# Placing moved into the next attention, normalisations re-spaced, image loads issued by SyncE

**Profiler page.** How to read it: one execution, slowest core, us unless ns; L and a number is a source line. 1 busy time by engine, 2 the same in 40 slices (tenths; PEclk the granted TensorE clock), 3 DMA queues, 4 the chain that set the end, 5 groups by cost and what they waited for, 6 DMA issues and landing times.

```text
span 4751.3 us, 86649 instructions
## 1 busy us (share of the span) xinstructions
PE 3822.8 (80%) x26016; PEld 2339.9 (49%) x26017; DVE 3469.6 (73%) x5710; ACT 2906.0 (61%) x5965; POOL 1161.4 (24%) x1002
## 2 busy tenths in 40 slices
PE   3796969969597796968969698795978969698876
PEld 1553636546364453635536364463635536364545
DVE  4786868768687786867768687786867768687872
ACT  2764838657384664837657385674847658385753
POOL 1022231223213122230222212132231222312225
PEclk9897979979799897979989798897989989799986
DMA  5202021020301212012020300212012020200001
GB/s 75 33 22 42 17 47 21 22 42 26 49 14 28 42 27 42 20 31 27 24 37 23 44 14 19 36 29 35 19 22 30 23 34 22 41 12 19 11 24 28
DMA packets 392608, 139.02 MB, mean 29 GB/s; under 512 B 308079, under 2 KB 383035, under 8 KB 392120
## 3 DMA queue, kind: packets, MB, share of 16 engines
q10 hardware_dynamic: 230400, 51.38, 9.3%
q1 hardware_dynamic: 130472, 53.08, 4.6%
q0 software_dynamic: 31248, 28.48, 2.3%
HBM read 91.60 MB, written 60.40 MB: 32 GB/s over the span
## 4 chain that ended last, share of the span: by engine, by line
PE 57%; DVE 18%; issue 10%; ACT 7%; ACTq 5%; SPq 1%; POOL 1%; DVEq 1%; DMA 0%; POOLq 0%
PE ps L710 18%; PE ps L675 16%; ACTq L843 5%; PE ps L554 5%; PE ps L652 4%; PE ps L640 3%; PE ps L568 3%; PE ps L583 3%; ACT att L971 2%; PE ps L730 2%; DVE att L1332 2%; ACT th L861 2%; DVE att L1334 2%; DVE st L1089 1%; PE ps L613 1%
## 5 line engine op out<-in xcount | busy, mean ns | idle before, releaser
L1334 DVE TENSOR_TENSOR att<-att 128x785 f16<-128x785 f32 x1600 | 1557.3, 977 | 252.2 <-ACT att L971 178.1
L971 ACT ACTIVATE att<-ps 128x785 f32<-128x785 f32 x1600 | 1315.9, 828 | 409.3 <-issue 225.2
L710 PE MATMUL ps<-att,v 128*128 128x393 f16 (+1 forms) x6400 | 1341.9, 332 | 83.3 <-DVE att L1334 67.6
L675 PE MATMUL ps<-kA 128*128 128x393 f16 (+1 forms) x3200 | 1075.6, 336 | 321.1 <-ACT att L971 268.0
L517 POOL DMA_INDIRECT out_dram<-fo,fidx x560 | 675.7, 1207 | 2660.2 <-DVE fo L1374 2506.6
L675 PE MATMUL ps<-kB,kA 128*128 128x393 f16 (+1 forms) x3200 | 1077.8, 337 | 0.0
L1332 DVE CAST att<-att 128x785 f16<-128x785 f32 x960 | 549.8, 573 | 393.9 <-ACT att L971 323.3
L710 PEld LDWEIGHTS ps<-att,v 128*128 128x128 f16 x6400 | 578.5, 98 | 520.0 <-DVE att L1334 145.7
L968 ACT ACTIVATE att<-ps 128x785 f16<-128x785 f32 x640 | 530.7, 829 | 205.5 <-PE ps L675 199.8
L675 PEld LDWEIGHTS ps<-kA 128*128 128x128 f16 x3200 | 316.6, 99 | 574.6 <-ACT att L971 288.4
L505 POOL DMA_INDIRECT expert_records<-rec,slot x400 | 417.4, 1043 | 433.4 <-DVE slot L1264 316.4
(11 more groups left out here) (191 smaller groups left out, 3591.8 us busy)
## 6 DMA issues: line engine op xcount, KB each, us to landing
frec<-expert_records SPq DMA_DIRECT2D x70, 528.0 KB
xpa<-in_x_dram ACTq DMA_DIRECT2D x32, 784.0 KB, 12.8
xpb<-in_x_dram ACTq DMA_DIRECT2D x32, 784.0 KB, 14.8
out_dram<-rec SPq DMA_DIRECT2D x16, 768.0 KB
out_dram<-fo,fidx POOLq DMA_INDIRECT x560
expert_records<-rec,slot POOLq DMA_INDIRECT x400
expert_records<-fillrec POOLq DMA_DIRECT2D x1, 2112.0 KB, 19.1
flat<-in_L_ffn_w_dram SPq DMA_DIRECT2D x2, 512.0 KB
```

The source lines that it names most:

```text
L675: last = nc.tensor.matmul(dst, kA[:, P * m:P * m + P], keys[:, u * UQ + off:u * UQ + off + n], start=keys is kA, stop=keys is kB)
L710: last = nc.tensor.matmul(dst, v3[:, m, 0:2 * D], part[:, k % HR, off:off + n], start=m == 0 and part is eh, stop=m == NT - 1 and part is el)
L971: nc.scalar.activation(e32[:, g % ER, :], pair(2 * (g % 2)), ACT.Exp, scale=float(D) ** -0.5, accum_out=rs[:, m, u:u + 1]).then_inc(s_exp, 1)
L1334: nc.vector.tensor_tensor(el[:, g % HR, :], e32[:, g % ER, :], eh[:, g % HR, :], ALU.subtract).then_inc(s_el, 1)
```

**Timings so far.**

| what | value |
|---|---|
| time, median of 3 runs | 4754.59 us (4742.78 to 4760.29) |
| profiled execution, its own time | 4753.03 us |
| its span in the trace | 4751.3 us |
| busy share of the span: TensorE, VectorE, ScalarE, GpSimd | 80%, 73%, 61%, 24% |
| granted TensorE clock, mean | 0.90 |
| chain that ended last: TensorE, VectorE, ScalarE's queue | 57%, 18%, 5% |
| one image (slots of one to slots of the next) | 282.9 us |
| cast of an attention step on VectorE (L1332), 6 steps in 10 | 573 ns |
| subtraction of an attention step on VectorE (L1334) | 977 ns |
| normalisation part 1 on VectorE, mix to attention of image 8 | 2692.56 to 2698.86 |
| its low parts (L1163) | 0.72 us |
| first scores of that attention (L675) | 2696.70 |
| first, eleventh and sixteenth subtraction of that attention | 2716.64, 2737.35, 2746.94 |

**Reference program.**

```python
t = unfold3x3(x)                                   # 3136 tokens, 576 values each
h1 = relu(t @ W1 + b1)
h = (t * sigmoid(h1 @ W2 + b2)) @ W3 + b3
h = concatenate([cls_tok, h], axis=1)              # 3137 tokens of 64
n = layernorm(h)
h = h + softmax(n @ n.T / sqrt(64)) @ n
x = layernorm(h)
idx, prb = argmax, max of softmax(x @ gate_w + gate_b)
pos = running count of idx over all tokens of all images - 1
kept = pos < 1.25 * T / 8
y = (relu(x @ w1[idx] + b1[idx]) @ w2[idx] + b2[idx]) * prb * kept
out = h + nan_to_num(y)
```

**Modification.** Four things are moved; no arithmetic is changed. The placing pieces leave `mix`, except for the running counts, which are made at product 17; the others are done by VectorE inside the next image's attention, at steps 9 (tile counts), 11 (tile experts), 12 (biases), 14 (records) and 15 (slots), with a chain of their own. Normalisation part 0 goes to products 14 to 17, part 1 into steps 0 and 1, part 2 to steps 5 to 8. The expert groups start one or two steps later, and the keys' transposes at steps 5, 12 and 13 instead of 2, 10 and 12. TensorE transposes the first normalised tiles before the last of the final token sums. The image loads are issued by SyncE, released by the products of the image before.

```diff
...
 
     FINISH = 9
     RLAG = 2
-    TURN_STEPS = (15, 33, 51, 70)
+    TURN_STEPS = (17, 35, 53, 71)
     HIDDEN_STEPS = tuple(range(s + 2, s + 2 + 2 * GT, 2) for s in TURN_STEPS)
     FINISH_STEPS = tuple(range(s + 19, s + 19 + FINISH) for s in TURN_STEPS)
     NF = FF // P
...
     NORM = (slice(0, 8), slice(8, 16), slice(16, NT))
     NPART = len(NORM)
     TURN_PART = (0, 1, 2, 2)
-    LATE_TURN = {2: 1, 10: 2, 12: 3}
-    KEYS_AT = {8: 4, 15: 8}
+    LATE_TURN = {5: 1, 12: 2, 13: 3}
+    KEYS_AT = {8: 4, 16: 8}
+
+    HIGH_AT = {4: 1, 10: 2}
 
     EARLY_CONV = {STEPS - 3: 0, STEPS: 1}
     EARLY_LOGITS = STEPS + 1
...
         s_dt = sem("vector_token_chain")
         s_dn = sem("vector_norm_chain")
         s_dp = sem("vector_post_chain")
+        s_dq = sem("vector_place_chain")
         s_df = sem("vector_expert_chain")
         s_pad = sem("image_loaded")
         s_conv = sem("conv_done")
...
                                  ).then_inc(f_ld[r], 16)
 
 
+            def load_image(b):
+
+                img = x[bass.ds(b, 1), :, :, :].rearrange("a c h w -> (a c) h w")
+                for dst in (xpa[0:C, 1:1 + H, 1:1 + W], xpa[C:P, 0:H, 1:1 + W],
+                            xpb[0:C, 1:1 + H, 1:1 + W], xpb[C:P, 1:1 + H, 0:W]):
+                    sp.dma_start(dst, img).then_inc(s_pad, 16)
+
+            def next_image(b):
+
+                sp.wait_ge(s_prod, b * (NCP * KT) + NCP * KT)
+                load_image(b + 1)
+
+
+            sp.wait_ge(s_border, 1)
+            load_image(0)
             sp.wait_ge(s_fill, 16)
             load_pair(0, 1)
+            next_image(0)
             load_pair(2, 0)
             load_pair(4, 1)
             write_rows(0)
-            with sp.Fori(1, B) as b:
-
+            with sp.Fori(1, B - 1) as b:
+
+                next_image(b)
                 sp.wait_ge(s_scat, b * (16 * NT))
                 load_pair(b * 4 + 2, 0)
                 load_pair(b * 4 + 4, 1)
                 write_rows(b)
+            sp.wait_ge(s_scat, (B - 1) * (16 * NT))
+            load_pair((B - 1) * 4 + 2, 0)
+            load_pair((B - 1) * 4 + 4, 1)
+            write_rows(B - 1)
             sp.wait_ge(s_scat, B * (16 * NT))
             load_pair(B * 4 + 2, 0)
             load_pair(B * 4 + 4, 1)
...
                     nc.tensor.matmul(taps(k)[:, CN:PN], w2p[C:P, kt, :], h1[C:P, c % HB, :],
                                      start=True, stop=True).then_inc(s_z2, 1)
 
-            def token_sums(t, c):
-
-                if c == 0:
+            def token_sums(t, c, kts=range(KT)):
+
+                if kts[0]:
+                    pass
+                elif c == 0:
                     pe.wait_ge(s_h1, t * NCP + NCP)
                 else:
 
                     pe.wait_ge(s_sum, t * NCP + c)
-                for kt in range(KT):
+                for kt in kts:
                     n = c * KT + kt
                     pe.wait_ge(s_prod, t * (NCP * KT) + (n + 1))
                     for a in range(2):
...
                         count(b)
                 if tok:
                     turn_tokens(t, NCP - 2)
-                    token_sums(t, NCP - 1)
+                    token_sums(t, NCP - 1, range(0, KT - 1))
                     turn(t, 0)
+                    token_sums(t, NCP - 1, range(KT - 1, KT))
                     turn_tokens(t, NCP - 1)
 
             pe.wait_ge(s_cst, 1)
...
         def _(act):
             for start in (s_cev, f_ye):
                 act.sem_inc(start, FROM)
-
-            def load_image(b):
-
-                img = x[bass.ds(b, 1), :, :, :].rearrange("a c h w -> (a c) h w")
-                for dst in (xpa[0:C, 1:1 + H, 1:1 + W], xpa[C:P, 0:H, 1:1 + W],
-                            xpb[0:C, 1:1 + H, 1:1 + W], xpb[C:P, 1:1 + H, 0:W]):
-                    act.dma_start(dst, img).then_inc(s_pad, 16)
 
             def relu(t, c):
                 act.wait_ge(s_conv, t * NCP + (c + 1))
...
                         router_evacuate(b, 2)
                         router_evacuate(b, 3)
                 if tok:
+                    high_parts(t, 0)
                     sums_out(t, NCP - 1)
-                    high_parts(t, 0)
                     keys_out(t, 0)
 
 
...
                     act.wait_ge(s_pv, FROM + base + (u + 1) * NT)
                     nc.scalar.copy(ctxT[:, u * UQ:(u + 1) * UQ], pair(4)).then_inc(s_cev, 1)
 
-                high_parts(b, 1)
-                if more:
-
-                    act.wait_ge(s_conv, (b + 1) * NCP)
-                    act.wait_ge(s_prod, (b + 1) * (NCP * KT))
-                    load_image(b + 1)
                 for g in range(STEPS):
                     u, m = divmod(g, NT)
                     act.wait_ge(s_sc, base + (g + 1))
...
                                          accum_out=rs[:, m, u:u + 1]).then_inc(s_exp, 1)
                     if g in LATE_TURN:
                         keys_out(b, LATE_TURN[g])
-                    if g == 7:
-                        high_parts(b, 2)
+                    if g in HIGH_AT:
+                        high_parts(b, HIGH_AT[g])
                     for q in range(4):
                         if g == TURN_STEPS[q]:
                             records_out(b, q // 2, q % 2)
...
                         hidden_out(B, p, r, t, LAST_FH_BANK[t % 2])
                     result_out(B, p, r)
 
-            act.wait_ge(s_border, 1)
-            load_image(0)
             act.wait_ge(s_wp, 1)
             act.wait_ge(s_cst, 1)
             mix(-1, False, True)
...
             weights = Chain(dve, s_dw, s_settled)
             tokc = Chain(dve, s_dt, s_settled, 17)
             normc = Chain(dve, s_dn, s_settled, 34)
-            postc = Chain(dve, s_dp, s_settled, 59)
+            postc = Chain(dve, s_dp, s_settled, 29)
+            placec = Chain(dve, s_dq, s_settled, 30)
             expc = Chain(dve, s_df, s_settled, 16)
 
             def over(v, n, k=None):
...
 
 
             def place_record(b):
-                link = postc.link
+                link = placec.link
                 esum = st[:, 10, :]
 
                 dve.wait_ge(s_lex, b + 1)
...
                                              bank(COUNT_BANK)[:, 0:NT * E].rearrange("p (t e) -> p t e", e=E),
                                              pre[:, :, 0:NT].rearrange("p e t -> p t e"), ALU.add))
             def place_tiles(b):
-                link = postc.link
+                link = placec.link
 
                 link(nc.vector.tensor_copy(n, pre[:, :, NT]))
                 link(nc.vector.tensor_scalar(tiles, n, 1.0 / P, (P - 1) / P - 0.5 + 0.5 / P, ALU.mult, ALU.add))
...
                 link(nc.vector.tensor_tensor(first, ends, tiles, ALU.subtract))
                 link(nc.vector.tensor_scalar(first, first, float(P), -1.0, ALU.mult, ALU.add))
             def place_slots(b):
-                link = postc.link
+                link = placec.link
 
                 link(nc.vector.tensor_tensor(pen[:, :, :], cnt[:, :, :],
                                              seen[:, :].unsqueeze(1).broadcast_to([P, NT, E]), ALU.add))
...
                 nc.vector.tensor_copy(slot[:, :], slotf[:, :]).then_inc(s_slot, 1)
                 link(nc.vector.tensor_tensor(seen[:, :], seen[:, :], n, ALU.add))
             def place_experts(b):
-                link = postc.link
+                link = placec.link
 
                 link(nc.vector.tensor_tensor(ehot[:, :, :], tileno[:, :, :],
                                              ends.unsqueeze(1).broadcast_to([P, FT, E]), ALU.is_ge))
                 link(nc.vector.tensor_reduce(ejf[:, :], ehot[:, :, :], AX_X, ALU.add))
                 link(nc.vector.tensor_scalar(ejf[:, :], ejf[:, :], float(E - 1), None, ALU.min))
                 link(nc.vector.tensor_tensor(ehot[:, :, :], eidx[:, :, :], over(ejf[:, :], E), ALU.is_equal))
+
+            def place_biases(b):
+                link = placec.link
 
                 link(nc.vector.tensor_copy(fbias[:, :, 0:HT], fbias[:, :, FT:LT]))
                 link(nc.vector.tensor_copy(ej[:, 0:HT], ej[:, FT:LT]))
...
                 nc.vector.tensor_copy(ej[:, HT:LT], ejf[:, :]).then_inc(s_ej, 1)
                 dve.wait_ge(s_ej, FROM + b + 1)
 
+            PLACE = {9: place_tiles, 11: place_experts, 12: place_biases, 14: place_record, 15: place_slots}
+
+            def place_all(b):
+                placec.at(b)
+                for piece in PLACE.values():
+                    piece(b)
+                placec.ends()
+
             def mix(b, post, tok):
                 t = b + 1
                 tokc.at(t)
                 postc.at(b)
 
-                pieces = {4: (residual, second_center), 6: (second_norm,), 13: (choose,), 15: (place_record, place_counts),
-                          16: (place_tiles, place_slots), 17: (place_experts,)}
+                pieces = {4: (residual, second_center), 6: (second_norm,), 13: (choose,), 17: (place_counts,)}
 
                 def then(n):
```

(51 more changed lines are left out.)

**Forecast.** TensorE bounds steady attention, but a serial chain sets the stretch before and into early attention. 15 images at 12 us (180) plus 10 for the first: 4754.6 - 190 = 4565 us, between 4490 and 4650 with 8 chances in 10.

**Outcome.** The kernel now needs 4.0% less time.

| | before | after |
|---|---|---|
| time, median | 4757.44 us (4742.78 to 4761.38, 4 runs) | 4565.7 us (4563.55 to 4567.14, 4 runs) |
| ratio after / before | | 0.9602, 95% interval 0.9581 to 0.9623 |
| span of the profiled execution | 4751.3 us | 4561.8 us |
| mean granted TensorE clock | 0.90 | 0.922 |

The changed kernel is 4.0% faster. The first fence is from the page of the changed kernel (busy us and share of the span by engine; the chain that ended last), the second shows its engines by stretch: width, busy us (instructions) of TensorE's matmuls, its weight loads, VectorE, ScalarE and GpSimd, granted TensorE clock, busy share of the DMA engines, GB/s. An image's residual addition came at 2625.56 before and comes at 2502.55 after, so each stretch is the old one less 123 us.

What follows compares the result with a forecast made beforehand.

Steps and rivals of the forecast that it cites:

- the first step sooner, and much of it given back: Start of attention: first step ends 30 us sooner; VectorE pacing early steps leaves 14 us at step 15, 12 counted.
- keys sooner: Between an image's last products and attention: placing gone and first normalisation spread over products 14 to 17, keys some 11 us earlier.
- its issues block nobody: Image loads before attention: SyncE has nothing else to do then, so issuing there frees ScalarE's queue, held 2699.19 to 2714.9.
- the share credited to the moved work: Between products and attention: moving placing and spreading the first normalisation is one of two chain pieces removed, keys some 11 us earlier.
- the two ends: Start and end of the run: the first image, without placing, gives some 10 us more; no term for the end.
- The forecast's way to a slower kernel: Steps 0 to 15 VectorE-bound, scatter 60 us later delays step 53 record loads: 30 us gain eaten, 4790 us; slower 0.03.

**Why the prediction was right in its total, and which of its steps were not.**

The measured 4565.7 us lie on the forecast of 4565 and inside 4490 to 4650. That close a hit is partly luck: terms that were off cancelled. The keys came 3.0 us earlier than forecast, and the first scores then came 5.6 us behind them, 3.3 us more than when the load is started later; the first image gave 9.5 us more than forecast, and the end of the run took 5.7 us that the forecast did not have.

**The main cause is that ScalarE no longer issues the image loads ahead of attention.** Moving only those issues to SyncE took the kernel from 4762 to 4593 us, 169 of the 192 us that the whole change gives. Starting them on SyncE later as well, after attention step 11, gave 4503.65 us. With all of the change but the loads left on ScalarE, the kernel took 4691 us, 72 less than before and 125 more than with the whole change. The trace of the kernel before shows why: the issues held ScalarE's queue from 2699.19 to 2714.9, the first scores had started at 2696.70, VectorE had been ready since 2700.7, and the first exponential came right behind the issues:

```profile
2703.64 11.27 ACTq L843 DMA_DIRECT2D xpb<-in_x_dram  x2
2715.08 0.83 ACT L971 ACTIVATE att<-ps 128x785 f32<-128x785 f32 x1 [15.14 <-issue]
```

The Trainium skill names the remedy in "Perfetto Trace Analysis", DMA Optimizations: where descriptor generation is the bottleneck, balancing DMAs over the engines that can issue them may help. The trace agrees: there are 15.7 us of issues in one piece, and taking them off ScalarE made an image's period 9.2 us shorter, and 14.9 us with the load started later as well.

**Right: the first step sooner, and much of it given back.** The forecast was 30 us sooner for the first step, of which 14 would be left at step 15 and 12 counted. Over 15 images the first cast came 26.7 us sooner, the subtraction of step 15 12.6 us (119.6 to 107.0), that of step 24 12.2, and the period shrank by 11.7. From the first cast to the subtraction of step 24 the changed kernel takes 59.3 us, the one before 44.8: 14.5 of the 26.7 us went there. VectorE paces these steps in the changed kernel, as forecast. In image 8 it is busy 51.53 of 59.30 us there, against 36.89 of 44.67 before; TensorE is busy 43.01 us, against 39.31. The columns are width, TensorE's matmuls, its weight loads, VectorE, ScalarE and GpSimd. The changed kernel, then the one before:

```profile
2566.70:2626.00 59.30, 43.01 (x263) 25.26 (x264) 51.53 (x109) 37.45 (x74) 8.60 (x8) 0.85 0.23 29
```

```profile
2716.03:2760.70 44.67, 39.31 (x263) 23.98 (x264) 36.89 (x57) 35.95 (x73) 0.00 (x0) 0.93 0.20 23
```

In steady attention TensorE is the bound in both (110.3 and 110.6 of 112 us).

**Right in direction, put too small: keys sooner.** With placing gone from between the products, 11 us were forecast and 14.0 measured (67.3 to 53.3).

**Wrong: "its issues block nobody".** The forecast said this of SyncE and had no term for what the moved load might hold up. On SyncE the loads start when the last products are done, and their transfer then runs while the engines return to the head of the loop. TensorE's waits there, ended by nothing that the profile shows, grew from 51.3 us (14 waits) to 99.8, and fell to 50.7 when the loads were started after step 11; the kernel then took 4500.04 us instead of 4565.7. So loading at that moment cost 66 us. That the engines wait for their own instructions there is an inference: the runs show that the wait grows when the load runs there, and neither what is waited for nor whether the issues or the transfer lengthen it. "DMA: Bandwidth & Descriptors" of the Trainium skill, Queues, rings and completion order, has refills on a runtime-internal queue row of the same 16 DMA engines, which serve the rows in turn, packet by packet. The profile does list instruction queues of 4.16 and 2.01 MB beside the loads, and the DMA engines were busy 0.82 of the time in the stretch of the loop's return, but no run here separates their packets.

**Wrong: the share credited to the moved work.** The forecast let placing and the re-spaced normalisation bring the keys forward as one of the two pieces of the gain. They did, and it bought little. With the loads on SyncE and started later, the kernel with all the moved work takes 4500.04 us and the one with none of it 4503.65, a difference inside their intervals. VectorE's time is carried from one stretch that it sets to the next: with the late loads the first cast comes 16.5 us sooner with the moved work (75.3 to 58.8), and step 24 only 1.0 us sooner (119.4 to 118.4). The two kinds of moved work are not alike, and with the loads started at once on SyncE each of the four combinations was measured:

| loads on SyncE, started at once | normalisations as before | normalisations re-spaced |
|---|---|---|
| placing in the mix stage | 4593 us | 4644 us |
| placing in the next attention | 4535 us | 4566 us |

Moving placing gains 58 to 78 us, and re-spacing the normalisations costs 30 to 50. Part 1, ahead of the first step, fills time in which VectorE would otherwise idle (before the first step of image 8 it waits 3.17 us with part 1 there, and 9.93 us without); within steps 0 and 1 it comes on top. The small sum, 28 us here and 4 with the late loads, is thus a gain and a loss. With the late loads the two were not measured apart, so whether moving placing alone would still gain there, below 4500 us, is open. (In three of the four the expert groups also start one or two steps later, and in the one with only the normalisations re-spaced, parts of placing come one product later than before.)

**Missed: the two ends.** The forecast took some 10 us from the first image, because its attention has no placing in it. It gave 19.5 us, and not for that reason: with the image loads moved alone it gave 22.6 us, and with all of the change but the loads it came 3.4 us later than before. About half of the gain has nothing to do with attention: TensorE's first wait, for the packed weights, ended 10.2 us earlier (64.1 to 53.9 us), as image 0 is now loaded behind the weights instead of beside them. Placing behind the last image lengthened the end by 5.7 us, which the forecast did not have. Both come once, and with 15 periods shorter by 11.7 us each they give the 189.5 us by which the span shrank.

The forecast's way to a slower kernel, in which the later scatter holds up the experts' record loads and VectorE's early steps eat the whole gain, did not come about. The records are scattered some 60 us later, yet TensorE waited for record loads only 13.5 us in the whole run.

**What to carry to other kernels.**

A DMA issue on a compute engine's queue costs that engine's time where it stands: look for it in front of the first instruction of a stage, and price it by what waits behind it (it had 5% of the chain here; taking it out gave 3.6% of the time, and 5.3% when the load was also started later). Then ask what the transfer itself collides with: a load that is not needed for 200 us should not run across a loop's return. Before moving work from one stretch to another, check whether the same engine sets both. And where one change moves several things, measure each alone: here one of them was a loss that another's gain hid.

**What the runs showed of the hardware that was not expected.**

- The wait at the head of a loop depends on other traffic. TensorE, which has some 3250 matmuls and weight loads an image, waited some 3.7 us each time with no image load in flight and up to 7.6 us with one of 3.1 MB. On VectorE the wait went from at most 2.6 to 5.7 us in the kernel with only the loads moved.
- Issuing the same four DMAs took SyncE 16.4 us (4.88 and 11.51) and ScalarE 15.7 us before: moving them does not make them shorter, it only takes them off an engine that has work. "DMA: Bandwidth & Descriptors" of the Trainium skill, Issuing engines are not separate DMA queues, says that initiating from another engine saves only the sequencer's time and that this is usually small beside the DMA itself. Here the time to initiate, 15.7 us for the four, is as long as the 12.8 and 14.8 us from the issue of one to its landing (medians before, for the two tiles), and the saving was the larger part of the gain.
- Loading image 0 behind the weights instead of beside them let the weights arrive 10 us earlier, and with them the first product.
